# Layer-norm statistics in column tiles, first groups opened at the first input chunk

## The diff under test

The statistics become one group instead of two: each chunk is multiplied by 32 columns of `ones` in four column tiles, for the mean and the mean square of either half of the positions, so mean lands on partitions 0 to 63 of one bank and mean square on 64 to 127. DVE and ACT form mean and reciprocal root on half as many columns, and two DMAs on the sync queue write them to memory (`lnd`) and read them back to all partitions. A unit's first WO, R and FK group waits for its input chunk by chunk rather than for all of them; it keeps its bank meanwhile, and every group takes the bank that the planner expects to be free first. The planner counts 4.5 us for the spread. The logarithm of the softmax sums is written in place, without the buffer `ld`. The core of the diff:

```diff
+SPREAD = 4.5
...
-        out += [("WO", u, oc, h) for oc in range(8)] + [("ST", u, 0, 0, h), ("ST", u, 0, 1, h)]
+        out += [("WO", u, oc, h) for oc in range(8)] + [("ST", u, 0, 0, h)]
...
+def gated(grp, k):
+
+    kind = grp[0]
+    if kind == "WO":
+        return grp[2] == 0 and grp[3] != 1 and k == 7
+    return kind in ("R", "FK") and grp[2] == 0 and k % (8 // pieces(halves_of(grp)[-1])) == 0
...
+        if grp[0] == "ST":
+            return 0.5 if grp[4] == FULL else 0.3
...
-            need = [("NM", grp[1], NHP - 1, 1), ("XF", grp[1], grp[2] // 2)]
+            need = [("NM", grp[1], k, 1), ("XF", grp[1], grp[2] // 2)]
         elif kind == "ST":
             need = [("WO" if grp[2] == 0 else "FV", grp[1], 7, grp[4])]
         elif kind in ("R", "FK"):
-            need = [("MX", grp[1], kind, x, pieces(x) - 1) for x in halves_of(grp)]
+            need = [("MX", grp[1], kind, x, k * pieces(x) // 8) for x in halves_of(grp)]
...
-            at["rstd", u, w, h] = act(at["var", u, w, h], 1.3 if h == FULL else 0.85)
+            at["rstd", u, w, h] = act(at["var", u, w, h], 0.85) + SPREAD
...
-            if kind == "ST" and grp[3] == 1 and grp[4] != FULL:
-                b = bank_of[grp[:3] + (0, grp[4])]
-            else:
-                b = banks_used[0] % 2
-                banks_used[0] += 1
-                now["pe"] = max(now["pe"], bank[b], ready(grp))
+            free = [b for b in (0, 1) if b not in held]
+            b = min(free, key=lambda b: (bank[b], b))
+            held[b] = grp
+            now["pe"] = max(now["pe"], bank[b])
             bank_of[grp] = b
+        now["pe"] = max(now["pe"], ready(grp))
...
-        if order[-1][0] == "mm" and order[-1][1] == grp:
+        if order[-1][0] == "mm" and order[-1][1] == grp and not gated(grp, k):
...
-            for queue in (chain, side):
-                if begun(queue):
+            for queue in (side, chain) if goal in side else (chain, side):
+                if begun(queue) and ready(queue[0]) is not None:
...
-                if begun(chain):
+                if begun(chain) and there(chain):
                     queue = chain
                 elif begun(side):
                     queue = side
-                elif there(chain):
+                elif there(chain) and (chain[0][0] != "ST" or beside):
...
+    lnd = nc.dram_tensor("lnd", [2, 4, 256], F32, kind="Internal")
...
-                            o0 = 256 if h != FULL and x else 0
+                            wq = (c1 - c0) // 2
                             for k in range(k0, k1):
-                                last = mm(out[:, o0:o0 + c1 - c0], ONES[:, :], ch(XKA if x else RG, k, c0, c1),
-                                          k == 0, k == 7)
+                                for c in range(4):
+                                    q0 = c0 + (c % 2) * wq
+                                    last = mm(out[32 * c:32 * c + 32, 0:wq], ONES[:, 0:32],
+                                              ch(XKA if c > 1 else RG, k, q0, q0 + wq), k == 0, k == 7, tp=(0, 32 * c))
...
-                                elif kind == "WO" and oc == 0:
-                                    pe.wait_ge(norm_done, n["NM", u, NHP - 1, 1])
-                                elif kind in ("R", "FK") and oc == 0:
-                                    for x in halves_of(grp):
-                                        pe.wait_ge(mix_done, n["MX", u, kind, x, pieces(x) - 1])
                                 elif kind == "FV" and oc == 0:
                                     pe.wait_ge(kact_done, n["FK", u, 7, halves_of(grp)[-1]])
+                            if kind == "WO" and oc == 0:
+                                pe.wait_ge(norm_done, n["NM", u, k1 - 1, 1])
+                            elif kind in ("R", "FK") and oc == 0:
+                                for x in halves_of(grp):
+                                    pe.wait_ge(mix_done, n["MX", u, kind, x, (k1 - 1) * pieces(x) // 8])
...
-                        act.activation(RST[:, c0:c1], RST[:, c0:c1], AF.Ln, bias=MUS[:, 16:17]).then_inc(a_step, 1)
+                        roots = SR[64:128, 0:(c1 - c0) // 2]
+                        act.activation(roots, roots, AF.Ln, bias=MUS[64:128, 16:17]).then_inc(a_step, 1)
                         step += 1
                         act.wait_ge(a_step, step)
-                        act.activation(RST[:, c0:c1], RST[:, c0:c1], AF.Exp, scale=-0.5).then_inc(rstd_done, 1)
+                        act.activation(roots, roots, AF.Exp, scale=-0.5).then_inc(rstd_done, 1)
...
-                        mean, sq = place["ST", u, w, 0, h], place["ST", u, w, 1, h]
-                        o0 = 0 if h == FULL else 256
-                        dve.wait_ge(mm_done["ST"], n["ST", u, w, 1, h])
-                        dve.tensor_copy(LNM[:, c0:c1], BANK[mean][:, 0:c1 - c0]).then_inc(mean_ev, 1)
+                        wq = (c1 - c0) // 2
+                        bank = BANK[place["ST", u, w, 0, h]]
+                        dve.wait_ge(mm_done["ST"], n[tok])
+                        if n[tok] > 1:
+                            dve.wait_ge(stat_out, 16 * (n[tok] - 1))
+                        dve.tensor_copy(SR[0:64, 0:wq], bank[0:64, 0:wq]).then_inc(mean_ev, 1)
                         dve.wait_ge(mean_ev, n[tok])
-                        own(dve.tensor_tensor(RST[:, c0:c1], LNM[:, c0:c1], LNM[:, c0:c1], ALU.mult))
+                        own(dve.tensor_tensor(SR[64:128, 0:wq], SR[0:64, 0:wq], SR[0:64, 0:wq], ALU.mult))
                         settle()
-                        dve.scalar_tensor_tensor(RST[:, c0:c1], RST[:, c0:c1], -1.0,
-                                                 BANK[sq][:, o0:o0 + c1 - c0], ALU.mult, ALU.add).then_inc(var_ev, 1)
+                        dve.scalar_tensor_tensor(SR[64:128, 0:wq], SR[64:128, 0:wq], -1.0,
+                                                 bank[64:128, 0:wq], ALU.mult, ALU.add).then_inc(var_ev, 1)
                     elif kind == "AP":
                         _, u, w, h, i = tok
                         c0, c1 = span(h)
                         if i == 0:
-                            dve.wait_ge(rstd_done, n["LN", u, w, h] if u < LAST else n_ln + n["TL", w, h])
...
+                def spread(tok, applied):
+
+                    c0, c1 = span(tok[3])
+                    wq, side = (c1 - c0) // 2, n[tok] % 2
+                    sp.wait_ge(rstd_done, n[tok])
+                    sp.dma_start(bass.AP(lnd, side * 1024, [[wq, 4], [1, wq]]),
+                                 bass.AP(SR, 0, [[32 * 256, 4], [1, wq]])).then_inc(stat_out, 16)
+                    if applied:
+                        sp.wait_ge(apply_done, applied)
+                    sp.wait_ge(stat_out, 16 * n[tok])
+                    sp.dma_start(bass.AP(LR, c0, [[2 * QT, 128], [QT, 2], [1, 2 * wq]]),
+                                 bass.AP(lnd, side * 1024, [[0, 128], [2 * wq, 2], [1, 2 * wq]])).then_inc(stat_in, 16)
...
+                    if tok[0] == "LA":
+                        spread(tok, before_norm[tok[1:]])
```

More of the change, by code:

```diff
@@ L72, in chain_of @@
             out += [(kind, u, oc, FULL) for oc in range(8)]
-    return out + [("ST", u, 1, 0, FULL), ("ST", u, 1, 1, FULL)]
+    return out + [("ST", u, 1, 0, FULL)]
 def tail():
@@ L122, in plan @@
     part, bank_of = {}, {}
-    bank, banks_used = [0.0, 0.0], [0]
+    bank, held = [0.0, 0.0], {}
     later = []
@@ L151, in ready @@
     def ready(grp):
-        kind = grp[0]
+        kind, k = grp[0], part.get(grp, 0)
         if kind in ("K", "V"):
@@ L217, in norm @@
         for b in (0, 1):
-            if h == FULL or b == bank_of["ST", u, w, 0, h]:
+            if b == bank_of["ST", u, w, 0, h]:
                 bank[b] = now["dve"]
@@ L262, in piece @@
         b = bank_of[grp]
+        del held[b]
         order.append(grp)
@@ L269, in piece @@
             at[grp] = bank[b] = now["pe"]
-            if grp[3] == 1:
-                norm(grp[1], grp[2], grp[4])
+            norm(grp[1], grp[2], grp[4])
         else:
@@ L286, in begun @@
     def begun(queue):
-        return bool(queue) and (0 < part.get(queue[0], 0) or queue[0][0] == "ST" and queue[0][3] == 1)
+        return bool(queue) and 0 < part.get(queue[0], 0)
     def there(queue):
@@ L292, in there @@
         r = ready(queue[0])
+        if r is not None and part.get(queue[0], 0) == 0:
+            r = max(r, min(bank[b] for b in (0, 1) if b not in held))
         return r is not None and r <= now["pe"]
@@ L381, in plan @@
             pace = heavy / (NB - b)
-            done = 0.0
+            done, beside = 0.0, True
             end = at["exp", waiting[0][0], waiting[0][1]] if waiting else now["pe"]
@@ L399, in plan @@
                 done += weight(queue[0])
+                beside = beside and queue[0][0] == "ST"
                 piece(queue)
@@ L425, in plan @@
             now["pe"] += 0.1
-    return order + tail()
+    return order + tail(), bank_of
 def ordinals(order):
```

(47 more changed lines are left out.)

## What the kernel has to compute

```python
# x: [16, 2048, 1024] f32; 16 heads of 64
q, k, v = (einsum('bsm,hmd->bhsd', x, kernel[i]) for i in range(3))
attn = softmax(einsum('bhsd,bhtd->bhst', q, k) / 65536, axis=-1)
o = einsum('bsf,fm->bsm', heads_side_by_side(attn @ v), WO[0])
x = layernorm(x + o)                      # (x - mean) / sqrt(var + 1e-5), over 1024
prev = x shifted by one position, zero at the first
xr, xk = mu_r * x + (1 - mu_r) * prev, mu_k * x + (1 - mu_k) * prev
y = sigmoid(xr @ W_r) * (square(relu(xk @ W_k)) @ W_v)
out = layernorm(x + y)
```

## The kernel as it stood

| what | value |
|---|---|
| time, median of 3 runs | 1712.31 us (1711.91 to 1909.94) |
| profiled execution's own time | 1710.99 us |
| its span on the slowest core | 1709.4 us (cores 1705.2 to 1709.4) |
| PE busy | 1586.0 us (93%) |
| ACT busy | 1210.3 us (71%) |
| DVE busy | 1056.5 us (62%) |
| exponentials of the scores, psa and psb | 522.7 + 521.7 us on ACT |
| chain that ended last: PE, DVE, issue, ACT, DMA | 79, 8, 6, 4, 2% |

### Its profile

One profiled execution on the slowest core, in us unless ns is written; L12 is line 12 of the kernel. 1 busy time (PEld: TensorE's weight loads), 2 busy tenths in 40 slices (PEclk: granted clock), 3 DMA queues, 4 the chain that ended last, 5 costly groups with the idle time before them and its releaser, 6 DMA issues.

```text
span 1709.4 us, 44064 instructions; the slowest of 8 cores (1705.2 to 1709.4 us)
## 1 busy us (share of the span) xinstructions
PE 1586.0 (93%) x15462; PEld 736.7 (43%) x15636; DVE 1056.5 (62%) x2081; ACT 1210.3 (71%) x1519; POOL 79.1 (5%) x128
## 2 busy tenths in 40 slices
PE   6999999999998999999999998999999999989786
PEld 3444445443444333334353444444334434443365
DVE  1334335865687477756567456587657946894686
ACT  1455577898888977876646645788888898789433
POOL 2013100000100010001000000100010000100000
PEclk8999999999999999999999999999999999999898
DMA  9849934332532395224321211633354333933201
GB/s 152 144 66 179 123 99 112 83 100 63 173 95 81 87 171 121 69 78 110 81 55 46 69 56 56 169 100 100 87 125 119 87 95 94 250 97 100 75 26 50
DMA packets 86179, 172.75 MB, mean 101 GB/s; under 512 B 9168, under 2 KB 19408, under 8 KB 85456
## 3 DMA queue, kind: packets, MB, share of 16 engines
q1 hardware_dynamic: 64528, 115.38, 23.8%
q0 software_dynamic: 21440, 54.53, 18.4%
HBM read 169.88 MB, written 31.46 MB: 118 GB/s over the span
## 4 chain that ended last, share of the span: by engine, by line
PE 79%; DVE 8%; issue 6%; ACT 4%; DMA 2%; DVEq 0%; POOL 0%; another core or an unknown queue 0%; ACTq 0%; POOLq 0%
PE psg L633 43%; PE pspv L633 14%; PE psa L633 9%; PE psb L633 7%; PE psds L633 6%; ACT pb L844 2%; DMA xtb<-xT 2%; DVE aba L1000 1%; DVE sb L1054 1%; DVE yb L1037 0%; DVE xka L1061 0%; DVE xra L1061 0%; DVE yb L1039 0%; DVE sb L1052 0%; DVE ya L1037 0%
## 5 line engine op out<-in xcount | busy, mean ns | idle before, releaser
L844 ACT ACTIVATE pb<-psa 128x1024 bf16<-128x1024 f32 x512 | 522.7, 1021 | 365.1 <-PE psa L633 356.6
L844 ACT ACTIVATE pb<-psb 128x1024 bf16<-128x1024 f32 x512 | 521.7, 1019 | 0.0
L633 PE MATMUL psg<-xtb,wr 128*128 128x512 bf16 x1240 | 314.2, 384 | 28.0 <-issue 12.5
L633 PE MATMUL pspv<-pb,vtb 128*32 128x512 bf16 x4096 | 316.7, 386 | 8.1 <-DVE ta L988 5.9
L1000 DVE TENSOR_TENSOR aba<-ta,rc 32x256 bf16<-32x256 f32 x512 | 213.1, 416 | 21.0 <-ACT rc L854 12.4
L633 PE MATMUL psb<-qtb,ktb 64*128 64x512 bf16 x1024 | 196.0, 377 | 17.4 <-ACT pb L844 12.5
L633 PE MATMUL psa<-qtb,ktb 64*128 64x512 bf16 x1024 | 199.9, 387 | 9.5 <-ACT pb L844 6.5
L633 PE MATMUL psds<-pb,one 128*32 128x256 bf16 x4096 | 201.9, 274 | 2.5 <-ACT ld L850 2.5
L633 PEld LDWEIGHTS psg<-xtb,wr 128*128 128x128 bf16 x1344 | 116.2, 98 | 171.1 <-issue 65.9
L633 PEld LDWEIGHTS psds<-pb,one 128*32 128x32 bf16 x4096 | 110.0, 97 | 116.3 <-issue 7.1
L633 PEld LDWEIGHTS pspv<-pb,vtb 128*32 128x32 bf16 x4096 | 62.2, 94 | 191.6 <-issue 191.6
(11 more groups left out here) (135 smaller groups left out, 1460.1 us busy)
## 6 DMA issues: line engine op xcount, KB each, us to landing
wr<-wsc SPq DMA_DIRECT2D x376, 256.0 KB, 2.8
xtb<-xT POOLq DMA_DIRECT2D x8, 1024.0 KB, 22.8
wsc<-wts POOLq DMA_DIRECT2D x32, 256.0 KB, 16.3
ya<-xT POOLq DMA_DIRECT2D x16, 512.0 KB, 9.1
yb<-xT POOLq DMA_DIRECT2D x16, 512.0 KB, 9.6
outT<-ya POOLq DMA_DIRECT2D x16, 512.0 KB, 6.1
wr<-wts POOLq DMA_DIRECT2D x24, 256.0 KB, 10.5
wsc<-wr SPq DMA_DIRECT2D x24, 256.0 KB, 5.2
```

What stands on the lines that cost most here:

```text
L633: return pe.matmul(out, lhsT, rhs, start=start, stop=stop, tile_position=tp, skip_group_check=True)
L844: act.activation(PB[:, pb + 1024 * e:pb + 1024 * (e + 1)], SQ[e][:, :], AF.Exp, scale=SCALE).then_inc(exp_done, 1)
```

## On the chip

Change in run time: +2.0%.

The changed kernel takes 1746.91 us (median of 4 runs, 1740.88 to 1752.37) against 1712.11 us: a ratio of 1.0203, interval 1.0161 to 1.0246. The kernel is slower, clear of the noise; whether by more than 2% the interval leaves open. Some executions of any of these kernels run slow, with one die at a lower clock (1909.94 us for the kernel before); ratios and comparisons use the others. The forecast of 1692 us missed, in direction too.

What follows compares the result with a forecast made beforehand. The prediction took PE to bound the kernel where the change acts: 24 us saved in statistics matmuls, less 4 us for PE idle and single-bank turns, net 20 us, giving 1692 us, range 1676 to 1710 us.

Steps and rivals of the forecast that it cites:

- PE sets the time: In stretches holding the norms PE is busy 96 to 98%; its saved filler time shortens the run unless ACT paces blocks.
- The saving in the statistics: Norm statistics matmuls: 2.2 us saved at each of nine full norms, 0.4 us at each of ten half norms, 24 us.
- What of it reaches the time: Where ACT is already at 86, part of the saving becomes PE idle; 4 us off for this and single-bank turns.
- The transfers, the failed step: Each norm's trip through memory, 4.5 us minus shorter DVE and ACT work, delays the next group; PE fills with other groups.
- The rival named, 1726 us: Side groups share one bank, weight reloads queue behind statistics transfers: 2 us at each of 19 norms; no separate chance given.
- The early opening: At each norm's next group: beginning the first group early gives PE up to seven matmuls more as filler.

## Afterwards

### Why the prediction was wrong

**Main cause, outright.** Mean and root of a norm now go through memory to reach all partitions. DVE works in order and met the missing read-back at 11 norms, waiting 54.7 us; evictions of WO groups stood behind it, so PE waited 36.1 us for banks, and ran at the lower clock after the long stops. With the two transfers left out, constants applied in their place and the order of all work kept, the kernel took 1696.9 us instead of 1746.9: the transfers cost 50 us and turn a gain of 0.9% into a loss of 2.0%. With the old order of the groups the transfers cost 2.3% (1.0165 against 0.9931 of the time before); there PE waited behind the same stops of DVE for other work, 13.8 us at the longest.

**PE sets the time.** The forecast read PE as busy 96 to 98% where the norms are and took PE time saved as time gained wherever ACT does not pace. Right while PE is fed, though those were two of the fuller stretches: in the kernel before, the 100 us around the last unit's norms have PE at 89.7. But it took from this that only PE or ACT can pace the blocks, and a chain of in-order engines can starve PE without any of them being busy: PE's busy time fell by 18.9 us while the span grew by 41.4 us.

**The saving in the statistics, 24 us.** Mechanism right, price too high for the new form and so saving too small. The forecast priced a narrow matmul at 0.041 us from eight of them, which includes the change-over to the next full-width matmul. In a row of 32 a round of four costs 0.11 us at 256 columns, that is 0.88 us a full norm (1.3 forecast), and 0.44 us a half norm (rounds 0.055 us apart), where the forecast had 1.3 us again because it took the weight loads for the limit. Nine times 2.6 and ten times 1.3 us are 36 us. The nine full and ten half norms were counted right, though nine full norms make 72 matmuls on each operand and not the 66 whose records the trace had. The records come near: with transfers left out PE was busy 1553.5 us instead of 1586.0, 32.5 us less. The Trainium skill, TensorE: Matmul & The Clock Gate, part on packing small matmuls, says that matmuls with few weight columns, so few output partitions, run at the same time when each is placed in its own column tile; the four that start within 0.01 us in the trace agree.

**What of it reaches the time.** The forecast took 4 us off. That was too little. Of the 32.5 us that PE saved, 14.1 us of span came through with the transfers left out (1709.4 to 1695.3); the score matmuls' and exponential sums' waits for ACT grew from 21.5 to 42.3 us. The kernel with the new statistics in the old order and no transfers was 0.7% faster than before, some 12 us. ACT paces more blocks than the averages over 100 us, 74 and 86 in the two stretches quoted, let one think.

**The transfers, the failed step.** The forecast put this term at nothing: it named the planner's 4.5 us, set shorter DVE and ACT work against it, and said that the delay falls on the next group, while PE fills with query, key and value groups. The term measured 50 us. Two errors. The size: 7.8 us at a quiet norm, and 16.4 and 22.6 us at the two where a 1 MB input load or twelve weight loads were under way. And the place: what waits is DVE, not the next group. The filler that should have covered the delay needs DVE to empty its bank, so it stopped too, after at most two groups. Telling the planner 8.0 us instead did not help (1750.0 us, one trip then 29.2 us); moving the twelve loads away halved that one delay, 22.6 to 11.3 us, with a time 7 us shorter, which is not clear of the noise.

**The rival named, 1726 us.** The forecast's strongest case against itself was that side groups wait for the one free bank and that weight reloads queue behind the statistics transfers, 2 us at each of 19 norms. Its direction was right and one clause came near: it had transfers and weight loads in one queue, but with the loads waiting for the statistics. It was the other way round: in the changed kernel PE waited 0.9 us for weights in all, and the statistics waited behind the loads. Its other clause, one bank for the side groups while the open group waits, is not what cost: with the order kept and the transfers left out the kernel is faster than before.

**The early opening.** Opening a group at its first chunk was forecast as a small help. It moves the time by 0.2% one way without the transfers and 0.4% the other way with them, neither clear of its interval. Put alone on the old two-bank statistics it made 1750.6 us; of the 39 us by which its span is longer, 12.8 us is work pushed behind the last score block and the rest stays open.

The range, 1676 to 1710 us, had no room for a wait whose length is set by other traffic. Such a term deserves a price of its own. Here the waits of the in-order engine, 54.7 us over 11 norms, are close to the 50 us that the term cost.

### What to carry to other kernels

A latency put in front of an in-order engine is paid by everyone whose work that engine also does; ask not who needs the data but what stands behind the waiting instruction. Before sending a few KB through memory on a queue that also carries weights, look up when the large transfers of all queues are issued, and price the trip at the worst of these moments. A saving on the bounding engine is worth only the part by which it stays the bound: read the waits for the next engine (here ACT) before adding up.

### What the runs showed of the hardware

- A write of 2 KB to memory on the sync queue took 1.6 us to the next issue at a quiet moment, 5.9 us with some weight and residual loads under way (there the twelve weight loads had been moved away), and 12.8 us right behind 3 MB of weight loads. The Trainium skill, Trainium Kernel Development and Optimization, section Key Constraints, says that the queues of several engines share the same 16 DMA engines and interleave; the case of the 1 MB load, issued by POOL at 633.39 us, ahead of a trip of 16.4 us on the sync queue is in keeping with it, but was not isolated: the sync queue had itself issued ten weight loads up to 633.2 us.
- Four column tiles of 128x32 weights over 128 columns start 0.055 us a round, 0.014 us a matmul, half of the 0.11 us a round over 256 columns. The time went with the columns, so the weight loads, 0.097 us each in the records and overlapping, did not set the pace.
- After 17.6 us without work the same form ran 1.85 times as long (3.14 us for 14 matmuls against 1.70), with a granted clock of 0.90 over the 100 us around it, where the kernel before had 0.98.
